# Two convolution layers on 16 images: the two images of a pair interleaved element by element

## The edit

In a pair the image becomes the innermost dimension: element (row step, column, image) in place of (row step, image, column). A tap is then a shift by 2 elements in a run of 96, and a product reads 4 runs of 96 (less the shift) for its 8 runs of 48. What works on one image reads and writes every second element. Host code lays `x` out and takes `out` apart accordingly. No instruction is added or taken away, and no shape changes in its number of elements.

```diff
         def image(n, i):
-            return pair(n).rearrange("p (t m x) -> p t m x", t=T, m=IMG)[:, :, i, :]
+            return pair(n).rearrange("p (t x m) -> p t x m", t=T, m=IMG)[:, :, :, i]
...
         # normalise1 (the same on GpSimd and VectorE)
-                        dst = P1[:, TILES1 * h + t, :].rearrange("p (r m x) -> p r m x", m=IMG, x=W)[:, 1 - t:ROWS1 - t, m, :]
+                        dst = P1[:, TILES1 * h + t, :].rearrange("p (r x m) -> p r x m", m=IMG, x=W)[:, 1 - t:ROWS1 - t, :, m]
...
         # normalise2
-                    src = Z[n % 2].rearrange("p (t m x) -> p t m x", m=IMG, x=W)[:, :, m, :]
-                    dst = P2[n % 2].rearrange("p (t m x) -> p t m x", m=IMG, x=W2)[:, :, m, :]
+                    src = Z[n % 2].rearrange("p (t x m) -> p t x m", m=IMG, x=W)[:, :, :, m]
+                    dst = P2[n % 2].rearrange("p (t x m) -> p t x m", m=IMG, x=W2)[:, :, :, m]
...
         # conv1
-                dst = banks[:, BANKS1[qd][k], 0:OUTN].rearrange("p (r x) -> p r x", x=W)
+                dst = banks[:, BANKS1[qd][k], 0:OUTN].rearrange("p (r y) -> p r y", y=ROW)
...
-                        o0, o1 = max(0, -dx), W - max(0, dx)
-                        src = xbuf[1][:, i, :].rearrange("p (r x) -> p r x", x=W)
-                        ins = nc.tensor.matmul(dst[:, :, o0:o1], w[1][:, i, t * P:(t + 1) * P], src[:, :, o0 + dx:o1 + dx],
+                        y0, y1 = IMG * max(0, -dx), IMG * (W - max(0, dx))
+                        src = xbuf[1][:, i, :].rearrange("p (r y) -> p r y", y=ROW)
+                        ins = nc.tensor.matmul(dst[:, :, y0:y1], w[1][:, i, t * P:(t + 1) * P], src[:, :, y0 + IMG * dx:y1 + IMG * dx],
...
         # conv2
-                dst = banks[:, bank, 0:(rows.stop - rows.start) * W].rearrange("p (r x) -> p r x", x=W)
+                dst = banks[:, bank, 0:(rows.stop - rows.start) * ROW].rearrange("p (r y) -> p r y", y=ROW)
...
-                    src = xbuf[2][:, i, :].rearrange("p (r x) -> p r x", x=W2)
+                    src = xbuf[2][:, i, :].rearrange("p (r y) -> p r y", y=ROW2)
...
-                        ins = nc.tensor.matmul(dst, wbuf[2][:, i, j * P:(j + 1) * P], src[:, rows, t:t + W],
+                        ins = nc.tensor.matmul(dst, wbuf[2][:, i, j * P:(j + 1) * P], src[:, rows, IMG * t:IMG * t + ROW],
```

More of the change, by code:

```diff
@@ L317, in by_image1 @@
         def by_image1(v):
-            return v.rearrange("p (t m x) -> p t m x", m=IMG, x=W)
+            return v.rearrange("p (t x m) -> p t x m", m=IMG, x=W)
         def d2(n, k):
@@ L607, in first_means @@
                 dve.wait_ge(plain_mm, IMG)
-                sums_of = banks[:, PLAIN_BANK, 0:QI * PLAIN_ROWS * W].rearrange("p (i y) -> p i y", i=QI)
-                step(nc.vector.tensor_reduce(first_mean, sums_of, AX_X, ALU.add))
+                sums_of = banks[:, PLAIN_BANK, 0:QI * PLAIN_ROWS * W].rearrange("p (n y m) -> p n m y", n=2, m=IMG)
+                step(nc.vector.tensor_reduce(first_mean.rearrange("p (n m) -> p n m", m=IMG), sums_of, AX_X, ALU.add))
                 step_landed()
@@ L685, in first_stream2 @@
                     at = slice(h * TILES1, (h + 1) * TILES1)
-                    by_image = gsc[1][:, h * IMG:(h + 1) * IMG].unsqueeze(1).unsqueeze(3).to_broadcast([P, TILES1, IMG, W])
+                    by_image = gsc[1][:, h * IMG:(h + 1) * IMG].unsqueeze(1).unsqueeze(1).to_broadcast([P, TILES1, W, IMG])
                     ins = tt(by_image1(s32_1[:, 2, :])[:, at, :, :], by_image1(banks[:, NEAR_BANK[2], 0:OUTN])[:, at, :, :], by_image, ALU.mult)
@@ L1118, in first_stream1 @@
                     at = slice(h * TILES1, (h + 1) * TILES1)
-                    ins = nc.scalar.activation(by_image1(s32_1[:, 1, :])[:, at, m, :], by_image1(banks[:, NEAR_BANK[1], 0:OUTN])[:, at, m, :],
+                    ins = nc.scalar.activation(by_image1(s32_1[:, 1, :])[:, at, :, m], by_image1(banks[:, NEAR_BANK[1], 0:OUTN])[:, at, :, m],
                                                ACT.Identity, bias=off1[:, i:i + 1], scale=gsc[1][:, i:i + 1])
@@ L1391, in normalise_last @@
                 for t in range(TILES1):
-                    dst = P1[:, TILES1 * (i // IMG) + t, :].rearrange("p (r m x) -> p r m x", m=IMG, x=W)[:, 1 - t:ROWS1 - t, m, :]
+                    dst = P1[:, TILES1 * (i // IMG) + t, :].rearrange("p (r x m) -> p r x m", m=IMG, x=W)[:, 1 - t:ROWS1 - t, :, m]
                     src = image(n, m)[:, (M1 - 1) * t:(M1 - 1) * t + ROWS1 - 1, :]
@@ L1423, in plain @@
                 part = PLAIN_ROWS * ROW
-                dst = banks[:, PLAIN_BANK, n * part:(n + 1) * part].rearrange("p (m t x) -> p t m x", m=IMG, x=W)
+                dst = banks[:, PLAIN_BANK, n * part:(n + 1) * part]
                 steps = T // PLAIN_ROWS
                 for k in range(steps):
-                    src = pair(n)[:, k * part:(k + 1) * part].rearrange("p (t m x) -> p t m x", m=IMG, x=W)
+                    src = pair(n)[:, k * part:(k + 1) * part]
                     ins = nc.tensor.matmul(dst, group_t, src, start=(k == 0), stop=(k == steps - 1))
@@ L1543, in layer2 @@
                     pe.wait_ge(wl2_done, k + 1)
-                rows = TILES2 * IMG
+                rows = TILES2
                 if (n, k) == (NP - 1, 3):
@@ L1608 @@
     arrays = {
-        "x": np.ascontiguousarray(np.asarray(x).reshape(NP, IMG, C, T, RB, W).transpose(4, 2, 0, 3, 1, 5).reshape(P, NP * PAIR)),
+        "x": np.ascontiguousarray(np.asarray(x).reshape(NP, IMG, C, T, RB, W).transpose(4, 2, 0, 3, 5, 1).reshape(P, NP * PAIR)),
         "w0": np.ascontiguousarray(np.tile(np.asarray(L0_conv_weight).transpose(1, 0, 2), (RB, 1, 1))),
@@ L1619 @@
     r = run_bass_kernel_spmd(nc, [{f"in_{k}": a for k, a in arrays.items()}], core_ids=[0])
-    rows = r.results[0]["out"].reshape(RB, C, NP, T, IMG, W)
-    return np.ascontiguousarray(rows.transpose(2, 4, 1, 3, 0, 5).reshape(B, C, H, W))
+    rows = r.results[0]["out"].reshape(RB, C, NP, T, W, IMG)
+    return np.ascontiguousarray(rows.transpose(2, 5, 1, 3, 0, 4).reshape(B, C, H, W))
```

## The computation

```python
x = x + _L0_conv_ref(_gn(x), L0_conv_weight, L0_conv_bias)   # 9x9, zero padding 4, kernels made from (sx, sy, angle)
x = x + _L1_conv_ref(_gn(x), L1_conv_weight)                 # 5x5, reflect padding 2, written with FFTs

def _gn(v, G=16, eps=1e-05):
    g = v.reshape(B_, G, C_ // G, H_, W_)
    m = jnp.mean(g, axis=(2, 3, 4), keepdims=True)
    s = jnp.var(g, axis=(2, 3, 4), keepdims=True)
    return ((g - m) / jnp.sqrt(s + eps)).reshape(v.shape)
```

## Where the time went without the edit

| what | value |
|---|---|
| time, median of the runs | 242.14 us |
| the profiled execution: its time, its span | 242.1 us, 240.3 us |
| granted TensorE clock | 1.00 in every stretch of the span |
| PE (matmul) busy | 232.7 us, 97% of the span, 1441 instructions |
| DVE (VectorE) busy | 211.6 us, 88% |
| ACT (ScalarE) busy | 153.2 us, 64% |
| chain that ended last | PE 67%, DVE 23%, ACT 4%, issue 4%, DMA 1% |
| its PE part by line | L1479 (layer 1) 33%, L1496 (layer 2) 33% |
| matmuls of L1479, of L1496 | 864, 495 |

### Profiler output for the unedited kernel

How to read it: one execution, slowest core, us unless ns; L and a number is a source line. 1 busy time by engine, 2 the same in 40 slices (tenths; PEclk the granted TensorE clock), 3 DMA queues, 4 the chain that set the end, 5 groups by cost and what they waited for, 6 DMA issues and landing times.

```text
span 240.3 us, 4153 instructions
## 1 busy us (share of the span) xinstructions
PE 232.7 (97%) x1441; PEld 144.9 (60%) x1441; DVE 211.6 (88%) x461; ACT 153.2 (64%) x329; POOL 4.4 (2%) x12
## 2 busy tenths in 40 slices
PE   4999999999999999999999999999999999999995
PEld 4855666565565665556666665556666665655554
DVE  4999999799999899999999998999997459978943
ACT  5889799897598487998637592527358004569210
POOL 1000000230000000000000000000000000000000
PEclk9999999999999999999999999999999999999999
DMA  6980022310034000003602000152020002521023
GB/s 215 371 342 4 23 66 55 75 47 0 3 102 112 3 1 0 3 0 106 205 4 98 0 4 0 45 162 108 1 101 0 0 0 64 149 100 66 37 98 98
DMA packets 8709, 17.24 MB, mean 72 GB/s; under 512 B 3312, under 2 KB 5616, under 8 KB 8688
## 3 DMA queue, kind: packets, MB, share of 16 engines
q1 hardware_dynamic: 7712, 16.64, 21.0%
q10 hardware_dynamic: 976, 0.34, 0.5%
HBM read 5.57 MB, written 4.72 MB: 43 GB/s over the span
## 4 chain that ended last, share of the span: by engine, by line
PE 67%; DVE 23%; ACT 4%; issue 4%; DMA 1%; DVEq 0%; ACTq 0%
PE banks L1479 33%; PE banks L1496 33%; DVE X L797 4%; DVE lo L764 2%; DVE whl L566 2%; DVE work L561 1%; DMA prm<-in_w 1%; DVE s L734 1%; ACT arg L1179 1%; DVE partU L750 1%; DVE s L497 1%; DVE s L737 1%; ACT junk L1099 1%; DVE s L743 1%; DVE arg L549 1%
## 5 line engine op out<-in xcount | busy, mean ns | idle before, releaser
L1479 PE MATMUL banks<-hi,whl 128*128 128x360 f16 (+4 forms) x576 | 99.1, 320 | 1.1 <-ACT whl L1183 0.6
L1479 PEld LDWEIGHTS banks<-hi,whl 128*128 128x128 f16 x576 | 55.9, 99 | 36.0 <-ACT whl L1183 1.2
L1479 PE MATMUL banks<-lo,whl 128*128 128x376 f16 (+4 forms) x288 | 51.6, 320 | 0.5 <-DVE lo L764 0.5
L1099 ACT ACTIVATE junk<-X 128x576 bf16<-128x576 f32 x56 | 38.1, 681 | 2.1 <-DVE X L797 0.5
L1479 PEld LDWEIGHTS banks<-lo,whl 128*128 128x128 f16 x288 | 28.0, 98 | 17.9 <-DVE lo L764 1.1
L1496 PE MATMUL banks<-lo,wh 128*128 128x384 f16 (+1 forms) x165 | 31.8, 323 | 0.0
L1496 PE MATMUL banks<-hi,wl 128*128 128x384 f16 (+1 forms) x165 | 31.8, 323 | 0.0
L1496 PE MATMUL banks<-hi,wh 128*128 128x384 f16 (+1 forms) x165 | 31.8, 323 | 0.0
L1155 ACT CAST hi<-work 128x416 f16<-128x416 f32 x32 | 16.6, 537 | 19.9 <-PE banks L1496 14.1
L1155 ACT CAST hi<-s 128x384 f16<-128x384 f32 x32 | 15.3, 509 | 18.3 <-DVE s L731 12.2
L1145 ACT ACTIVATE work<-work,gof,gsc 128x26 f32<-128x26 f32 (+1 forms) x48 | 23.3, 576 | 3.6 <-DVE gof L662 3.6
(11 more groups left out here) (138 smaller groups left out, 231.5 us busy)
## 6 DMA issues: line engine op xcount, KB each, us to landing
X<-in_x SPq DMA_DIRECT2D x8, 576.0 KB, 9.5
out<-X SPq DMA_DIRECT2D x7, 576.0 KB, 3.0
work<-X SPq DMA_DIRECT2D x8, 432.0 KB, 3.8
whl<-work SPq DMA_DIRECT2D x24, 64.0 KB, 2.0
work<-X SPq DMA_DIRECT2D x8, 144.0 KB, 3.6
stage<-in_w SPq DMA_DIRECT2D x1, 640.0 KB, 7.3
work<-X SPq DMA_DIRECT2D x32, 12.0 KB, 2.3
out<-X SPq DMA_DIRECT2D x1, 384.0 KB, 2.6
```

The lines of the kernel that those rows point to most:

```text
L1099: nc.scalar.activation(waste, image(n, m), function, accum_out=sums[c][:, col:col + 1]).then_inc(sums_done[c], 1)
L1479: ins = nc.tensor.matmul(dst[:, :, o0:o1], w[1][:, i, t * P:(t + 1) * P], src[:, :, o0 + dx:o1 + dx], start=(first and part == 0 and t == ...
```

## On the chip

The kernel needs nearly the same time, 0.17% less.

The changed kernel takes 241.75 us where the kernel before took 242.09 us in the same runs: ratio 0.9983, 95% interval 0.9975 to 0.9992. One slow run of each kernel (350.05 us of this one, 411.67 us of the one before) is left out of the ratio. The changed kernel is faster by 0.3 us, clear of noise, and within 2%. The profiled execution took 241.71 us with a span of 239.9 us.

What follows compares the result with a forecast made beforehand. TensorE, 97% busy and 67% of the chain (about 161 us), was taken as the bound; about 1.2 ns off each of 1,000 or so matmuls made 1.2 us, giving 241.0 us, between 239.0 and 242.4.

Steps and rivals of the forecast that it cites:

- the distance between matmul starts: TensorE, layers 2 and 1: 165.2 and 156.7 ns against 160.0 and 152.6 for the columns; 4 to 5 ns to be had.
- halving the runs: Each TensorE matmul: half the runs at the same columns saves about 1.2 ns of 5.2; 2.8 ns stay.
- the half-width products' 84.0 ns: TensorE products of 192 columns in 4 runs of 48: starts 84.0 ns apart, 4.0 ns over their columns.
- about 1,000 matmuls on the chain: TensorE's 161 us on the chain at 161 ns each: about 1.2 ns saved per matmul, 1.2 us in all.
- ScalarE's sums and normalisations: ScalarE, 38.1 + 16.6 + 14.6 us busy: expected to keep their length at every second element; ACT only 64% busy.
- The way to the other side: ScalarE's stride costs 2.2 ns an element for 1.2; groups grow some 60 us, time near 252 us; over 2% slower 0.06.

## Looking back

### Why the prediction was right about TensorE's pace and wrong about the gain

The main cause of the small gain: the interleaving saves TensorE about 1.5 ns a matmul, and most of that, about 0.9 us, is given back because ScalarE's operations on one image, which now touch every second element, became 6 to 8% longer and stand in the chain ahead of TensorE until 112 us. With the operations on one image put back to runs of 48 (on other elements than the convolution needs, but as many) and TensorE left as changed, the kernel took 240.86 us, where the whole change took 241.75. Each was compared with the kernel before in its own set of runs: ratios 0.9933 (interval 0.9916 to 0.9950) and 0.9983 (0.9975 to 0.9992). The stride alone, in the kernel before, costs 0.3% (ratio 1.0030, interval 1.0018 to 1.0043). The measured 241.75 us lies in the stated range of 239.0 to 242.4, but that range takes in the time before, 242.14 us, so it would have held without any gain.

Point by point:

- That the change acts on the distance between matmul starts, of which only 4 to 5 ns each were to be had: right. Layer 2 went from 165.2 to 163.6 ns, layer 1 from 156.7 to 155.2.
- That halving the runs saves about 1.2 ns: somewhat low, 1.5 to 1.6 were measured. The prediction split the excess by the half-width products' 84.0 ns, read over 20 matmuls whose starts the trace gives to 10 ns, which leaves half a nanosecond open. A kernel whose layer 2 reads a single run (162.5 ns) settles it: about 0.4 ns a run, with 2.5 ns left at a single run and 2.1 ns that would come with each matmul whatever it reads, for the 0.3 and 2.8 ns of the prediction. The Trainium skill, "TensorE: Matmul & The Clock Gate", section "Wait — 56ns, not 53.3ns?", gives N / 2.4 GHz plus about 2.5 ns from start to start at the high clock; the trace agrees, 162.5 ns for 384 columns in one run.
- That about 1,000 matmuls on the chain make 1.2 us: nearly the right sum by luck, from a saving that is too small and too many matmuls. With ScalarE's accesses in runs and TensorE's as changed, nearly all of the gain came behind 112 us (1.3 us there, on some 780 matmuls), not behind 75 us; ahead of it TensorE's idle time grew from 1.23 to 1.77 us and swallowed its share. VectorE and ScalarE set the pace for longer once TensorE is quicker.
- The step that failed: that ScalarE's sums and normalisations would keep their length with the number of elements, and that ScalarE, busy 64%, had room for more. The sums went from 681 to 734 ns, scale and offset from 658 to 696 and from 912 to 978. The busy share says nothing of the stretch in question: from 20 to 112 us ScalarE was busy 76.81 of 92.00 us before, and its sums feed the statistics and come ahead of the high halves in its queue. TensorE's idle time there rose from 1.23 to 2.54 us, 0.5 us of it with the quicker TensorE alone and the rest with the stride. Sums alone put back to runs took 241.30 us, about half of the way from 241.75 to 240.86; how the loss divides between sums and scale and offset is not shown more closely. So the predicted 1.1 us became 0.3.
- The way to the other side that it named, a stride that makes ScalarE slow, was the right mechanism with a far too high price: the copy with 40 elements between neighbours costs 2.2 ns an element, a step of 2 adds 53 ns / 576 = 0.09 ns an element to the sums. The 60 us of extra work were 5.0 us. For the 252 us that it named no sum was given.

The Trainium skill, "SBUF — State Buffer", section "Specifications (TRN2)", says that at least two hits on each line of 16 bytes are needed for full bandwidth, which float32 elements at a step of 2 have; by that alone the stride would be free and the time that of the kernel with ScalarE back in runs, 240.86 us. The same row adds that each crossing to a new line pays a penalty, and at a step of 2 there are twice as many crossings. Here VectorE shows no cost and ScalarE does. The rows of VectorE's sum over one image, before and then after (min/median/max in ns):

```profile
L839 DVE TENSOR_REDUCE sums<-X x4: 743/744/753, 201.7 to 203.7; 128x1 f32<-128x576 f32 x4
```

```profile
L839 DVE TENSOR_REDUCE sums<-X x4: 743/746/754, 201.6 to 203.6; 128x1 f32<-128x576 f32 x4
```

The same 576 elements, taken at a step of 2, cost VectorE 2 ns and ScalarE 53 ns.

### What to carry to other kernels

A layout that pleases the engine with the highest busy share is paid for by whoever reads the other dimension: before summing the gain, list every access that turns from runs into steps, and see in which stretch those instructions stand ahead of the bounding engine. A gain of a nanosecond or two per matmul counted here only in the stretch where TensorE never waits, and the quicker TensorE made that stretch shorter. A better trade might keep the interleaving for TensorE and move ScalarE's sums away from the step of 2; the sums alone back in runs, on other elements than the statistics need, took 241.30 us (ratio 0.9949), but no form of it that computes the reference was tried.

### What the runs showed of the hardware

- Each separate run of columns in the data that a matmul reads costs TensorE about 0.4 ns at the granted clock of 1.00: 165.2, 163.6 and 162.5 ns for 384 columns in 8, 4 and 1 runs.
- A step of 2 in float32 makes ScalarE 6 to 8% slower: 681 to 734 ns where only the read is stepped (576 elements), 658 to 696 and 912 to 978 ns where read and write are (336 and 624). VectorE shows nothing of the kind: 744 and 746 ns for a sum over 576 elements, 468 and 450 ns for a scale and offset of 336.
